# Moving attention's stages by a slot, a second bank for one gate product, and the first batch ahead of the tables

## What was changed

The stages of the slots are put in another order; the fourth gate product (number 3) of a batch uses bank 6 instead of bank 5; the tables are made in two new stages, `setup` and `setup_router`, behind the first batch's normalisation; the first batch's rows and context are loaded ahead of the gate weights, and the padded convolution kernel is stored at the first batch's `rows` stage instead of at its load. The waits for the tables move to the stages that use them.

```diff
 def operands(b):
     return [("load", b), ("load_values", b), ("normalise_x", b), ("apply_x", b), ("turn_query", b, 0),
-            ("turn_query", b, 1), ("gates", b), ("gates_log", b), ("sum_values", b), ("values", b), ("decays", b), ("parts", b), ("norms", b),
-            ("rows", b)]
+            ("turn_query", b, 1), ("setup", b), ("sum_values", b), ("gates", b), ("gates_log", b),
+            ("values", b), ("decays", b), ("parts", b), ("setup_router", b), ("norms", b), ("rows", b)]
 def slots(b):
     a, e, f, o = b, b - 1, b - 2, b + 1
     yield [("step", a, 0), ("turn_h", e, 7), ("sums", e), ("gate_up", f, 0), ("turn_shares", f), ("load", o)]
     yield [("step", a, 1), ("share", f, 0), ("spread", e), ("gate_low", f, 0), ("gate_up", f, 1),
-           ("share", f, 1), ("normalise_x", o)]
-    yield [("step", a, 2), ("weighted", a, 0), ("load_values", o), ("gate_low", f, 1), ("gate_up", f, 2),
-           ("share", f, 2), ("turn_h", a, 0), ("apply_x", o)]
-    yield [("step", a, 3), ("weighted", a, 1), ("residual", e), ("gate_low", f, 2), ("gate_up", f, 3),
-           ("share", f, 3), ("turn_h", a, 1), ("turn_query", o, 0)]
-    yield [("step", a, 4), ("weighted", a, 2), ("turn_query", o, 1), ("statistics", e), ("gate_low", f, 3),
-           ("gate_up", f, 4), ("share", f, 4), ("turn_h", a, 2)]
-    yield [("step", a, 5), ("weighted", a, 3), ("normalise", e), ("gates", o), ("gate_low", f, 4),
-           ("gate_up", f, 5), ("share", f, 5), ("turn_h", a, 3), ("gates_log", o)]
-    yield [("step", a, 6), ("weighted", a, 4), ("turn_x", e, 0), ("turn_x", e, 1), ("sum_values", o),
-           ("decays", o), ("turn_h", a, 4)]
-    yield [("step", a, 7), ("weighted", a, 5), ("gate_low", f, 5), ("values", o), ("router", e), ("parts", o),
-           ("down", f, 0), ("turn_h", a, 5), ("norms", o)]
-    yield [("step", a, 8), ("weighted", a, 6), ("logits", e), ("down", f, 1), ("store_x2", f),
+           ("share", f, 1)]
+    yield [("step", a, 2), ("weighted", a, 0), ("load_values", o), ("normalise_x", o), ("gate_low", f, 1),
+           ("gate_up", f, 2), ("share", f, 2), ("turn_h", a, 0)]
+    yield [("step", a, 3), ("weighted", a, 1), ("apply_x", o), ("gate_low", f, 2), ("gate_up", f, 3),
+           ("share", f, 3), ("turn_h", a, 1), ("residual", e)]
+    yield [("step", a, 4), ("weighted", a, 2), ("turn_query", o, 0), ("gate_low", f, 3), ("gate_up", f, 4),
+           ("share", f, 4), ("statistics", e), ("turn_h", a, 2), ("turn_query", o, 1)]
+    yield [("step", a, 5), ("weighted", a, 3), ("gates", o), ("gate_low", f, 4), ("normalise", e),
+           ("gate_up", f, 5), ("share", f, 5), ("turn_h", a, 3)]
+    yield [("step", a, 6), ("weighted", a, 4), ("gate_low", f, 5), ("gates_log", o), ("turn_x", e, 0),
+           ("turn_x", e, 1), ("turn_h", a, 4), ("sum_values", o), ("decays", o)]
+    yield [("step", a, 7), ("weighted", a, 5), ("values", o), ("down", f, 0), ("router", e), ("turn_h", a, 5),
+           ("parts", o)]
+    yield [("step", a, 8), ("weighted", a, 6), ("norms", o), ("logits", e), ("down", f, 1), ("store_x2", f),
            ("turn_h", a, 6), ("rows", o), ("shares", e)]
     yield [("weighted", a, 7)]
...
-        banks.plan((name, b, 0, at[0]), 5 + (at[0] % 2 if b >= B - 2 else at[0] == 1))
+        banks.plan((name, b, 0, at[0]), 5 + (at[0] % 2 if b >= B - 2 else at[0] in (1, 3)))
...
# TensorE: the pick product, from ahead of the loop into the stage "setup"
-    pe.wait_ge(setup_made, 1)
-    pe.wait_ge(group_ready, 1)
-    for c in range(3):
-        ins = pe.run.matmul(bank_t[7][:, 0:NI], row_of[0:NH, 1, c, :], head_in[:, :], start=(c == 0), stop=(c == 2))
-    ins.then_inc(pick_summed, 1)
...
# ScalarE, VectorE: the same table work, from ahead of the loop into "setup" and "setup_router"
+        if name == "setup_router":
+            act.wait_ge(router_loaded, 64)
+            act.run.copy(w_router[0][:, :, :], wr_raw[:, :, :]).then_inc(router_high, 1)
...
# transfers
+    load_batch(0)
     sp.run.dma_start(wif_raw[:, :, :, :], io["w_if"].rearrange("(c k p) n -> p c k n", p=P, c=3)
                      ).then_inc(gate_w_loaded, 16)
...
-                sp.wait_ge(ssm_padded, 1)
-                sp.run.dma_start(kpad_d[:, P:P - 1 + L], io["ssm"][:, 1:L]).then_inc(kpad_stored, 16)
-                sp.run.dma_start(kpad_d[:, 0:P], pad).then_inc(kpad_stored, 16)
+        elif name == "rows" and b == 0:
+            sp.wait_ge(ssm_padded, 1)
+            sp.run.dma_start(kpad_d[:, P:P - 1 + L], io["ssm"][:, 1:L]).then_inc(kpad_stored, 16)
+            sp.run.dma_start(kpad_d[:, 0:P], pad).then_inc(kpad_stored, 16)
```

More of the change, by code:

```diff
@@ L579, in tensor_attention @@
                     for name, b, *at in order:
-                        if name == "turn_query":
+                        if name == "setup":
+                            pe.wait_ge(setup_made, 1)
+                            for c in range(3):
+                                ins = pe.run.matmul(bank_t[7][:, 0:NI], row_of[0:NH, 1, c, :], head_in[:, :], start=(c == 0),
+                                                    stop=(c == 2))
+                            ins.then_inc(pick_summed, 1)
+                        elif name == "turn_query":
                             t = at[0]
@@ L583, in tensor_attention @@
                             pe.wait_ge(emptied, n)
-                            pe.wait_ge(pick_ready, 1)
                             pe.wait_ge(xq_ready, b + 1)
@@ L623, in tensor_attention @@
                                 pe.wait_ge(decay_exp, n)
+                                pe.wait_ge(pick_ready, 1)
                                 bank, filled, emptied, m = banks.at("rows", b)
@@ L667, in tensor_attention @@
                             all_emptied("turn_x", b)
+                            pe.wait_ge(router_split, 1)
                             bank, filled, emptied, n = banks.at(name, b)
@@ L694, in tensor_attention @@
                             pe.wait_ge(emptied, n + 1)
+                            pe.wait_ge(group_ready, 1)
                             share_pe(b, 0, at[0])
@@ L699, in scalar_attention @@
                 def scalar_attention():
-                    act.wait_ge(router_loaded, 64)
-                    act.run.copy(w_router[0][:, :, :], wr_raw[:, :, :]).then_inc(router_high, 1)
                     pieces = dict(weight_pieces(0, stages))
@@ L704, in scalar_attention @@
                     for name, b, *at in order:
-                        if name == "weights2":
+                        if name == "setup_router":
+                            act.wait_ge(router_loaded, 64)
+                            act.run.copy(w_router[0][:, :, :], wr_raw[:, :, :]).then_inc(router_high, 1)
+                        elif name == "weights2":
                             key = ("gate_up", B - 1, 0, JH - 1) if b < GH else ("down", B - 1, 0, ST - 1)
@@ L801, in vector_attention @@
                     dve.wait_ge(setup_zeroed, 1)
[L802 to L831, removed]
                     pieces = dict(weight_pieces(0, stages))
@@ L836, in vector_attention @@
                         x = x_t[b % 4]
-                        if name == "weights2":
+                        if name == "setup":
+                            dve.wait_ge(gate_w_loaded, 64)
+                            for lo in (0, NH):
+                                at_ = 32 if lo else 0
+                                dve.run.tensor_copy(w_if[:, 0, :, at_:at_ + NH], wif_raw[:, 0, :, lo:lo + NH])
+                                dve.run.tensor_tensor(w_if[:, 1, :, at_:at_ + NH], wif_raw[:, 1, :, lo:lo + NH],
+                                                      wif_raw[:, 2, :, lo:lo + NH], ALU.add)
+                            dve.wait_ge(patterns_made, 1)
+                            for a in range(2):
+                                lo = 32 if a == 0 else 0
+                                for c in range(3):
+                                    dve.run.tensor_copy(
+                                        row_of[:, a, c, :].rearrange("p (r n) -> p r n", n=DH)[:, :, c * NI:(c + 1) * NI],
+                                        ident_b[0:GW, lo:lo + NH].rearrange("p (i r) -> p r i", r=4))
+                            dve.settle(dve.run.tensor_reduce(head_sum[:, :], ident_b[0:NH, 0:NH].rearrange("p (i r) -> p i r", r=4),
+                                                             AX, ALU.add))
+                            dve.run.tensor_copy(head_in[:, :], head_sum[:, :]).then_inc(setup_made, 1)
+                        elif name == "setup_router":
+                            dve.wait_ge(pick_summed, 1)
+                            dve.run.tensor_copy(pick[:, 0, :], bank_t[7][:, 0:NI])
+                            dve.run.tensor_scalar(pick[:, 1, :], bank_t[7][:, 0:NI], -1.0, None, ALU.mult).then_inc(pick_ready, 1)
+                            dve.wait_ge(patterns_made, 2)
+                            dve.wait_ge(router_loaded, 64)
```

(15 more changed lines are left out.)

## What the kernel has to compute

```python
# layer 0, attention: q = layernorm(x), k = v = context
ig, fg = concat(q, k, v) @ Wi + bi, concat(q, k, v) @ Wf + bf
log_D = tril(cumsum differences of log_sigmoid(fg)) + ig
D = exp(log_D - rowmax(log_D))
C = (qh @ kh.T / sqrt(32)) * D                       # 16 heads
h = (C / (max(|sum(C)|, exp(-rowmax)) + eps)) @ vh
x = x + per_head_norm(h) * ln_scale
# layer 0, feed-forward: 8 dominant experts, top-8 router shares w
h = layernorm(x); gate, up = split(h @ gate_up[g])
x = x + sum_g w[:, g] * ((silu(gate) * up) @ down[g])
# layer 1: long convolution attention and routed feed-forward (not touched)
```

## The kernel as it stood

| | before |
|---|---|
| median of 3 runs | 2199.75 us (2199.74 to 2213.33) |
| profiled execution | 2205.48 us |
| its span | 2203.4 us |
| PE busy, share of the span | 1995.1 us, 91% |
| DVE busy | 1481.3 us, 67% |
| ACT busy | 785.8 us, 36% |

### One profiled run, no edit

How to read it: one execution, slowest core, us unless ns; L and a number is a source line. 1 busy time by engine, 2 the same in 40 slices (tenths; PEclk the granted TensorE clock), 3 DMA queues, 4 the chain that set the end, 5 groups by cost and what they waited for, 6 DMA issues and landing times. The chain is left out here.

```text
span 2203.4 us, 35159 instructions
## 1 busy us (share of the span) xinstructions
PE 1995.1 (91%) x13798; PEld 1672.8 (76%) x13798; DVE 1481.3 (67%) x2847; ACT 785.8 (36%) x1548; POOL 627.3 (28%) x459
## 2 busy tenths in 40 slices
PE   4789999999999999889999999699988987988997
PEld 2467777777777778779999999577767776767887
DVE  4688787878888887555555555378866875774664
ACT  3444444444444443132222222244544434222332
POOL 1333233333232322100000000177765630002453
PEclk7589999999999999999999999899999986999999
DMA  3211111111111111412222221453544434325564
GB/s 98 86 49 58 58 58 58 59 58 58 59 58 59 58 65 42 163 58 96 96 103 99 96 96 68 150 178 122 170 134 125 144 126 136 115 77 172 147 169 73
DMA packets 111750, 214.64 MB, mean 97 GB/s; under 512 B 14242, under 2 KB 34786, under 8 KB 110562
## 3 DMA queue, kind: packets, MB, share of 16 engines
q1 hardware_dynamic: 104194, 195.30, 26.5%
q0 software_dynamic: 7392, 17.11, 3.9%
HBM read 136.11 MB, written 76.34 MB: 96 GB/s over the span
## 5 line engine op out<-in xcount | busy, mean ns | idle before, releaser
L1337 PE MATMUL psum<-kv,toep 128*128 128x288 f32 x1280 | 324.1, 415 | 42.4 <-ACT yx L1385 26.5
L1337 PEld LDWEIGHTS psum<-kv,toep 128*128 128x128 f32 x1280 | 246.3, 194 | 117.5 <-ACT yx L1385 32.6
L162 PE MATMUL psum<-xn_t_h,w_gate_h 128*128 128x256 f32 x768 | 232.9, 303 | 5.1 <-DVE th L286 3.2
L1007 POOL TENSOR_SCALAR_AFFINE_SELECT operands<-operands 128x512 f32<-128x512 f32 x128 | 85.7, 673 | 513.0 <-ACT operands L741 512.8
L162 PE MATMUL psum<-xn_t_h,w_up_h 128*128 128x256 f32 x768 | 217.3, 283 | 0.0
L163 PE MATMUL psum<-xn_t_l,w_up_h 128*128 128x256 f32 x768 | 217.3, 283 | 0.0
L163 PE MATMUL psum<-xn_t_l,w_gate_h 128*128 128x256 f32 x768 | 217.1, 283 | 0.0
L164 PE MATMUL psum<-xn_t_h,w_gate_l 128*128 128x256 f32 x768 | 217.0, 283 | 0.0
L164 PE MATMUL psum<-xn_t_h,w_up_l 128*128 128x256 f32 x768 | 216.6, 282 | 0.0
L269 ACT ACTIVATE th<-psum 128x256 f32<-128x256 f32 x192 | 73.8, 385 | 384.9 <-PE psum L164 384.9
L159 POOL TENSOR_TENSOR rstd<-rstd,minus_half 128x2 f32<-128x2 f32 x48 | 35.8, 746 | 541.1 <-DVE rstd L155 541.1
(11 more groups left out here) (300 smaller groups left out, 4828.1 us busy)
## 6 DMA issues: line engine op xcount, KB each, us to landing
toep<-ssm_padded_scratch SPq DMA_DIRECT2D x64, 256.0 KB, 3.5
kx<-in_ctx_pairs SPq DMA_DIRECT2D x32, 384.0 KB, 4.4
x_scratch<-x_all SPq DMA_DIRECT2D x21, 512.0 KB, 2.8
x_all<-in_x SPq DMA_DIRECT2D x16, 512.0 KB, 3.9
operands<-in_ctx_t SPq DMA_DIRECT2D x16, 512.0 KB, 4.8
xn_t_scratch<-xn_t_h SPq DMA_DIRECT2D x16, 512.0 KB, 2.7
xn_t_scratch<-xn_t_l SPq DMA_DIRECT2D x16, 512.0 KB, 3.6
xn_t_h<-xn_t_scratch SPq DMA_DIRECT2D x16, 512.0 KB, 3.6
```

The lines of the kernel that those rows point to most:

```text
L162: pe.run.matmul(out, lhs[0], rhs[0], start=first, stop=False)
L1007: pool.run.affine_select(out=diag, in_=diag, compare_op=ALU.is_ge, fill=0.0, base=0, pattern=[[0, 2], [0, 2], [1, P]], channel_multiplier= ...
L1337: ins = pe.run.matmul(out, w[:, (o - k) * P:(o - k + 1) * P], pairs, start=(k == 0), stop=(k == o))
```

## A guess before measuring

The prediction took TensorE to set the attention stage's pace, with two waits per batch. From 2199.75 us it subtracted 26 us for full batches and 4 us for the start: about 2170 us, range 2148 to 2194.

## On the chip

Change in run time: -1.6%.

The changed kernel takes 2170.75 us (median of 4 runs, 2169.61 to 2171.9) beside 2203.81 us for the kernel before on the same chip (median of 4 runs, 2199.74 to 2213.33): ratio 0.9844, 95% interval 0.9822 to 0.9865.

What follows compares the result with a forecast made beforehand.

Steps and rivals of the forecast that it cites:

- The first hole: Attention batch, head-row transposes: TensorE idle 2.10 us behind ScalarE's decay logarithm; shrinks to a stop of about 1.5 us.
- The second hole: Attention batch, down product: TensorE idle 1.74 us for the low half behind VectorE's decay chain; should close.
- VectorE's longer queue: Attention batch: the reordered, longer VectorE queue may cost 0.3 us more.
- 2 us a batch over 13 batches, 26 us: Attention stage: idle time falls from 3.84 to 1.8 us a batch, saving 26 us over some 13 full batches.
- Each hole was priced by its own length: Attention batches: holes of 2.10 and 1.74 us, together 3.84 us, shrinking to 1.8 us, were counted as time saved.
- Only the full batches were counted: Attention stage: the saving of about 2 us was taken over some 13 full batches.
- The start: First batch: statistics some 6 us earlier with rows loaded first; weights landing only near 39 us, so 4 us kept.
- The second bank: Fourth gate product in bank 6 instead of bank 5: saves only a few tenths.

## Afterwards

### Why the prediction came out right in its sum, and where its steps missed

Forecast were 2170 us (2148 to 2194); the kernel takes 2170.75 us. The forecast saving was 30 us from 2199.75 us, the measured one 33.1 us from 2203.81 us. The main cause is the one named: the order of stages in ScalarE's and VectorE's queues left TensorE two holes in each batch, 2.10 and 1.74 us long. With the new order alone and the old start, the kernel took 2173.46 us beside 2204.12 us, 30.7 us of the 33 us of the whole change. With only two stages moved, the logarithm of the decay gates (ScalarE) and the low half of the last gated product (VectorE), it took 2180.52 us, 23.6 us less. In a batch at a mean granted clock of 1.00, though, these two moves bring 0.94 us (54.06 to 53.12 us) of the 1.94 us that the whole new order brings. The other half comes from the other moves, for which the sum had no gain.

- *The first hole was put down to the logarithm ahead of slot 6's exponential, and was to shrink from 2.10 us to about 1.5 us at the next weighted product.* Right: that product now stops for 1.65 us, behind the logarithm and the turned rows' copies. The table load in the chain took 1.28 us in the trace. The Trainium skill, "ScalarE: Activation LUTs", section "What ACT_TABLE_LOAD costs", gives about 1283 ns; the trace agrees.
- *The second hole, 1.74 us, was put down to the low half behind the decay chain.* Right: with the low half alone moved, TensorE's waits for it, 9.1 us in all, were gone. But closing it gave only 0.59 us in a batch at clock 1.00 (54.06 to 53.47 us), as other waits came in its place: 0.5 us at the second down product, 0.4 us at the scores and 0.2 us for the copy that frees a bank.
- *VectorE's longer queue was to cost 0.3 us a batch.* Too small: the scores (the product of queries and keys) wait 0.88 us a time for it. The idle time left is 2.53 us a batch, not 1.8 us.
- *2 us a batch over 13 batches, 26 us.* Measured 2.25 us a batch, 27.0 us over twelve. Of the 2.25 us, 1.92 us come in batches at clock 1.00 (54.06 to 52.14 us), and 0.30 us of these are matmul time and not holes. The rest is fewer and cheaper batches with stretches at half clock, which the sum didn't have.
- *Each hole was priced by its own length, and the clock at nothing.* This failed. The two moves together bring 0.94 us in a batch at clock 1.00 and not 2 us, and what the lower clock costs depends on which of them is made. The logarithm moved alone made the kernel slower, 2213.48 us beside 2202.43 us, though its batches at clock 1.00 were 0.36 us shorter. The batches at a lower clock made the loss: eight of twelve took about 3 us longer. At clock 1.00 the two moves simply add up (0.36 and 0.59 us alone, 0.94 us together); in whole kernel times they don't (11.1 us lost, 11.0 us gained, 23.6 us gained together).
- *Only the full batches were counted.* This missed the first two, for which there is no feed-forward of two batches earlier to fill TensorE with. In the kernel before it stopped there for 6.39 and 5.28 us, behind a block of ScalarE's queue that held the logarithm, its table loads and splits of weights:

```profile
66.25 0.69 PE L654 MATMUL psum<-ident,h_rows 128*128 128x128 f32 x2 [6.39 <-ACT h_rows L747]
115.01 0.69 PE L654 MATMUL psum<-ident,h_rows 128*128 128x128 f32 x2 [5.28 <-ACT h_rows L747]
```

  With the logarithm alone moved, the first of these stops fell to 1.46 us. From the second to the fourth copy of the row tables, which comes once a batch, the changed kernel gained 9.0 us (a lead of 7.29 us at the second, 16.27 us at the fourth). Not all of this need be the order's: that stretch took 105.1 to 108.4 us in the three kernels with the logarithm in its old place and 99.2 to 102.2 us in the five with it moved, so at least about 3 us of it go with the order.
- *The start: 6 us earlier, 4 kept, since the first weights come late.* The mechanism was right, the size near: the statistics began 7.05 us earlier and ScalarE waited 3.31 us for the weights, which were in use at 35.37 us and not 39 us. With the start alone changed, 4.5 us were gained (ratio 0.997 to 1.0, barely clear of noise).
- *The second bank: only a few tenths.* Nothing of it shows: without it the kernel took 2168.0 us at 52.38 us a batch, with it 2170.75 us at 52.36 us.
- *Behind the attention the sum had no term.* In the profiled executions the lead was 43.27 us at the sixteenth batch's row tables and 34.4 us at the end. The convolution, whose code isn't touched, took 384.5 us beside 375.9 us of before. Its time goes with the granted clock: in these and the six other kernels it took 375.3 to 375.9 us at a mean clock of 0.98, 377.3 and 378.9 us at 0.97, and 381.8 and 384.5 us at 0.96. The changed kernel without the second bank, with the same order of stages, took 375.7 us at 0.98, so this isn't tied to the new order. Why the clock was lower there stays open.

So the sum was hit partly by luck: two amounts that were not in it, about 9 us more in the first batches and about 9 us lost behind the attention, offset each other.

### What to carry to other kernels

Where engines walk one common list, look for the stage whose input comes late (here a logarithm between two table loads, and a scan chain) and ask what stands behind it in that engine's queue: what the bottleneck needs soonest goes ahead of it. A hole's length is not yet the gain: 1.74 us closed brought 0.59 us a batch, as the next wait took its place. Compare moves on batches at the same granted clock before calling them dependent on each other: there the two moves here add up, while by the kernel's time one alone lost 11 us and both gained 24 us. Count the batches at the ends separately, since a hole that is 2 us with other work to fill it was 6 us without.

### What the hardware showed that was not expected

A hole costs more than its length where TensorE's clock falls behind it. With the logarithm alone moved, TensorE idled 2.12 us of the stretch from 554 to 557 us, and then had a granted clock of 0.50 (1.2 GHz) between 560 and 563 us; the batch took 3.04 us longer than its neighbour at a clock of 1.00, which idled just as long (3.91 us: 56.74 - 52.83 and 53.70 - 49.79). The Trainium skill, "TensorE: Matmul & The Clock Gate", section "Part 1: The HAM clock gate", knows two clocks, 1.2 and 2.4 GHz; the windows of 0.50 and 1.00 agree, and the values between are read as means over both. In the kernel before, the clock fell behind the logarithm's hole:

```profile
547.00:550.00 3.00, 0.90 (x10) 0.61 (x12) 0.23 (x1) 2.99 (x5) 0.64 (x1) 0.93 0.00 0
550.00:553.00 3.00, 3.00 (x25) 1.91 (x19) 2.97 (x5) 1.37 (x4) 0.72 (x2) 0.50 0.36 143
553.00:556.00 3.00, 3.00 (x14) 2.46 (x13) 2.90 (x4) 0.80 (x3) 1.97 (x1) 0.50 0.52 206
```

and such a batch took only 1.10 us longer than one at clock 1.00, though its matmuls were busy 2.87 us longer (52.78 - 49.91). VectorE was busy 2.97 and 2.90 us of those windows, and in that batch the second hole doesn't appear, as the slower matmuls filled the time in which TensorE would have waited. With both stages moved, a batch at a mean clock of 0.97 had TensorE busy 1.16 us longer than its neighbour at 1.00 (51.02 and 49.86 us) and was as long, 53.13 and 53.12 us. So in these kernels half clock costs little where TensorE would otherwise wait, and its full length where TensorE alone sets the pace. Why the clock fell in some batches and not in their neighbours, the runs don't settle.
